# Quantised weights rebuilt from gathered table rows instead of selection matmuls

## The chip, the cores and the metric

The kernel runs on one core of a Trainium2 chip. The metric is the device time of one execution in microseconds (us), as the median of three runs. The engines are named PE (TensorE), DVE (VectorE), ACT (ScalarE), POOL (GpSimd) and SP (SyncE). Each works through its own queue of instructions in order; semaphores tie them together.

## The reference, cut to what matters

One transformer layer: a layer norm of x, then attention and a gated feed-forward net side by side, both on the normed x. x is (2, 1024, 1024), so there are 2048 tokens; 32 query heads share 8 key/value heads. The feed-forward weights are stored as 4-bit numbers with a scale and a zero point for each group of 128 input rows. `g_idx` names the group of each row.

```python
def _dequant(qw, qz, sc, g_idx):
    shifts = jnp.arange(8, dtype=jnp.uint32) * 4
    wq = qw[:, None, :] >> shifts[None, :, None] & NIB       # 8 weights in a word, along rows
    wq = wq.reshape(-1, qw.shape[1]).astype(jnp.float32)
    zq = qz[:, :, None] >> shifts[None, None, :] & NIB       # 8 zeros in a word, along columns
    zq = zq.reshape(qz.shape[0], -1).astype(jnp.float32) + 1.0
    return sc[g_idx] * (wq - zq[g_idx])
w_gu = _dequant(qweight_gu, qzeros_gu, scales_gu, g_idx_gu)      # 1024 x 5504
inter = jnp.einsum('bsh,hf->bsf', x, w_gu)
gate, up = (inter[..., :INTER], inter[..., INTER:])
h = jax.nn.silu(gate) * up
w_d = _dequant(qweight_down, qzeros_down, scales_down, g_idx_down)   # 2752 x 1024
return jnp.einsum('bsf,fh->bsh', h, w_d)
# around it: xn = layernorm(x); s = attention(xn); g = silu(ffn(xn)); out = x + s * g
```

## The kernel before

Three stages run one behind the other, and each engine has its list of work written out by hand for all three.

**First stage** (`project_qkv`, to about 290 us): the norm, the transpose of x, the projections to q, k and v. Beside it VectorE builds the tables for the weights of the feed-forward net: scales split into three bf16 parts, and zeros.

**Second stage** (`attend_and_expand`). It is a list of steps. Step k works on head k (64 heads: 2 sequences x 32) and on unit k of gate/up (88 units: 22 tiles of 128 hidden columns x 4 token blocks of 512). The last 24 units run without a head. A step has eight slots, i = 0 to 7. In each slot TensorE does: the scores of one key tile (`scores`), in six of the eight slots the scores again for a later pair of heads, of which only the row maxima are wanted (`pe_maxima`, tile `mx_ps`), the output products of the head before (`outputs`), and six matmuls of gate/up (`gate_up`).

VectorE masks and reduces `mx_ps` (`dve_maxima`); TensorE may write the next maxima only when the last were reduced, since `mx_ps` is one buffer. ScalarE takes the exponentials. GpSimd zeroes the part above the diagonal (`affine_select`, L1513) and forms the low halves of the probabilities, p minus its rounding (L1518), four pairs of tiles a head. All large products are made in split precision: a rounded part, and the rest.

**The rebuild of the weights** runs beside this in the same steps, one tile of 128 columns ahead of its use. A tile of gate/up has 8 rounds of 128x256, and a tile of down has 4 of 128x256. A round is a chain over four engines:

- TensorE multiplies a 0/1 selection by the scale and zero tables, so that each partition gets the scale and zero of its group, in `sz_ps` (`pe_rebuild`, L1093 for gate/up, L1098 for down).
- VectorE takes the 4-bit numbers out of the words (L1380, L1394), subtracts the zero (L1385, L1399), and multiplies by the scale into `wf` (L1403). `wf` has two buffers, and a round waits for the low half of the round before last.
- ScalarE rounds `wf` to fp16 (L1208, L1213).
- GpSimd forms the low half, `wf` minus the rounding (L1492, L1495).

The slots are 1 and 5 for gate/up, 3 and 7 for down (in the third and fourth unit of a tile). For each tile the scale and zero tables are also rebuilt, over ScalarE and GpSimd (`tables`: L1279 to L1297, L1538, L1544), and VectorE forms the selection for down (`select`: L1429 to L1440).

The gated activations: ScalarE takes silu of the gate, VectorE multiplies by up (L1454), ScalarE rounds (L1273), and GpSimd forms the low half of h (`hidden`, L1532). SyncE stores both.

**Third stage** (`finish`): the output projection of attention, the down product, and the sum with x. Its first pieces already run beside the last 24 units.

Of the kernel before, what the change touches and what calls it, by code (L numbers as in the profile page):

```python
# [8 lines left out]
ALU = mybir.AluOpType  # L9
# [31 lines left out]
HALF_NIB = NIB // 2  # L41
# [6 lines left out]
TABLE = 6  # L48
# [72 lines left out]
def load_scales(sp, z_d, scales_gu, zw, scw, gu_loaded, j, u):  # L121

    w = tile_width(j)
    for k in range(3):
        sp.dma_start(scw[32 * k:32 * k + G_GU, u, :, 0:w],
                     scales_gu.rearrange("g (h f) -> g h f", h=2)[:, :, j * P:j * P + w]).then_inc(gu_loaded[u], 16)
    for h in range(2):
        first = h * (INTER // NIB) + j * (P // NIB)
        sp.dma_start(zw[0:G_GU, u, :, h, 0:w // NIB], z_d[:, :, first:first + w // NIB]).then_inc(gu_loaded[u], 16)


# [7 lines left out]
def load_groups(sp, g_idx_d, idx, idx_loaded, j):  # L139

    w = tile_width(j)
    sp.dma_start(idx[:, 0:w],
                 g_idx_d.rearrange("(a i) -> a i", a=1)[:, bass.ds(j * P, w)].broadcast_to([64 + G_D, w])
                 ).then_inc(idx_loaded, 16)


def build_table(dve, step, first, part, raw, hold, rest, mid, words, zeros):

    rows = raw.shape[0]
    if part == 0:  # L150
        if not isinstance(first, int) or first >= 1:
            dve.wait_ge(step, first)
        dve.tensor_scalar(hold, raw, W_SCALE, None, ALU.mult).then_inc(step, 1)
        dve.wait_ge(step, first + 1)
        dve.scalar_tensor_tensor(rest, raw, W_SCALE, hold, ALU.mult, ALU.subtract).then_inc(step, 1)
    if part == 1:
        dve.wait_ge(step, first + 2)
        dve.tensor_copy(mid[64:rows], rest[64:rows]).then_inc(step, 1)
        dve.tensor_copy(hold[32:64], rest[32:64]).then_inc(step, 1)
    if part == 2:  # L160
        dve.wait_ge(step, first + 4)
        dve.tensor_tensor(hold[64:rows], rest[64:rows], mid[64:rows], ALU.subtract).then_inc(step, 1)
    if part == 3:
        dve.wait_ge(step, first + 5)
        for o in range(2):
            last = dve.tensor_copy(zeros.rearrange("g h (c o) -> g h c o", o=2)[:, :, :, o], words[:, o].bitcast(U8))
        last.then_inc(step, 1)
# [2294 lines left out]
```

## Time and profile before

| | |
|---|---|
| median of 3 runs | 2204.38 us (2203.75 to 2204.47) |
| span of the profiled execution | 2202.6 us |
| TensorE busy | 2179.7 us, 99% |
| VectorE busy | 1523.5 us, 69% |
| GpSimd busy | 1334.6 us, 61% |
| ScalarE busy | 1014.1 us, 46% |
| granted TensorE clock | 0.999 of full speed |

The span is the time from the first to the last instruction of the profiled execution; the three runs' own times are measured outside it, and the median lies 1.8 us above the span. That execution has no other time of its own. Busy shares are means over stages: in the attention stage GpSimd and VectorE are far busier than over the whole. Matmuls are pipelined, so their shown durations overlap; what one of them adds is read from the chain.

### The profile page before, as it was taken

What the parts mean: (1) busy time and instruction counts of PE and PEld (TensorE: products, weight loads), DVE (VectorE), ACT (ScalarE), POOL (GpSimd) and SP (SyncE); (2) the same over time, 40 slices, a digit from 0 to 9 for tenths busy, and PEclk for the clock granted to TensorE, in tenths of its full rate; (3) what the DMA queues carried; (4) which work ended last, traced back from release to release, by engine and by line L of the source; (5) the groups of instructions that cost most, each with busy time, mean ns of one, the idle gap of its engine ahead of it and who ended that gap; (6) DMA issues with size and microseconds to landing.
All of it is one profiled execution on the core that took longest, in us unless ns stands there. A gap on an engine that the chain in (4) does not pass through costs nothing.

```text
span 2202.6 us, 39253 instructions
## 1 busy us (share of the span) xinstructions
PE 2179.7 (99%) x14856; PEld 1106.4 (50%) x14856; DVE 1523.5 (69%) x2272; ACT 1014.1 (46%) x1918; POOL 1334.6 (61%) x1398
## 2 busy tenths in 40 slices
PE   7999999999999999999999999999999999999998
PEld 4555545555555555555555555444444444444443
DVE  5677767777777777777777773377858865555564
ACT  4333156666666666666666667344322221111211
POOL 4855588788878887888878888367620013332332
PEclk9999999999999999999999999999999999999999
DMA  6344212433243332333333333455359874333332
GB/s 206 99 109 101 48 33 59 74 64 59 63 76 76 68 51 71 71 73 69 59 66 66 74 52 61 72 164 172 101 163 327 277 262 149 110 110 110 110 116 89
DMA packets 296128, 230.01 MB, mean 104 GB/s; under 512 B 191664, under 2 KB 260782, under 8 KB 292868
## 3 DMA queue, kind: packets, MB, share of 16 engines
q1 hardware_dynamic: 295940, 227.51, 39.9%
q8 instruction: 117, 1.92, 0.4%
q14 instruction: 71, 0.58, 0.1%
HBM read 136.54 MB, written 90.78 MB: 103 GB/s over the span
## 4 chain that ended last, share of the span: by engine, by line
PE 97%; DVE 1%; ACT 1%; issue 1%; POOL 0%; DMA 0%; DVEq 0%; ACTq 0%; POOLq 0%
PE gu_ps L1183 39%; PE out_ps L1897 9%; PE qk_ps L726 9%; PE out_ps L1877 8%; PE mx_ps L1080 6%; PE sc_ps L1124 6%; PE dn_ps L1886 5%; PE dn_ps L1897 4%; PE o_ps L1146 4%; PE v_ps L709 2%; PE o_ps L1150 2%; PE sz_ps L1093 2%; PE sz_ps L1098 1%; PE tr_ps L695 1%; PE dn_ps L1889 1%
## 5 line engine op out<-in xcount | busy, mean ns | idle before, releaser
L1183 PE MATMUL gu_ps<-xT,wg 128*128 128x512 f16 x4128 | 983.7, 378 | 0.4 <-DVE h L1454 0.4
L1518 POOL TENSOR_TENSOR room<-room 128x1152 f16<-128x1152 f32 x256 | 539.2, 2106 | 40.7 <-ACT room L1232 27.8
L1183 PEld LDWEIGHTS gu_ps<-xT,wg 128*128 128x128 f16 x4128 | 367.7, 97 | 377.6 <-DVE h L1454 0.9
L1232 ACT ACTIVATE room<-sc_ps 128x512 f32<-128x512 f32 (+3 forms) x768 | 349.0, 489 | 369.1 <-PE sc_ps L1124 365.4
L2244 POOL TENSOR_TENSOR xT<-arena,xT 128x1024 f16<-128x1024 f32 x40 | 85.1, 2129 | 411.1 <-ACT xT L2012 411.1
L1513 POOL TENSOR_SCALAR_AFFINE_SELECT room<-room 128x128 f32<-128x128 f32 x512 | 143.8, 296 | 140.8 <-ACT room L1232 140.8
L1361 DVE TENSOR_REDUCE part<-mx_ps 128x2 f16<-128x1024 f32 x128 | 157.0, 1227 | 100.3 <-PE mx_ps L1080 100.2
L1361 DVE TENSOR_REDUCE shift<-mx_ps 128x2 f16<-128x1024 f32 (+3 forms) x256 | 212.8, 831 | 8.8
L726 PE MATMUL qk_ps<-xT,w 128*128 128x512 f16 x960 | 212.8, 379 | 0.0
L1124 PE MATMUL sc_ps<-arena 97*128 97x512 f16 (+3 forms) x768 | 209.7, 327 | 2.3 <-ACT room L1232 2.1
L1146 PE MATMUL o_ps<-arena,room 128*128 128x65 f16 x2240 | 191.1, 191 | 0.0
L1080 PE MATMUL mx_ps<-arena 96*128 96x512 f16 (+3 forms) x768 | 188.0, 325 | 0.6 <-DVE shift L1361 0.6
L1150 PE MATMUL o_ps<-arena,room 128*128 128x33 f16 x2304 | 184.0, 178 | 0.0
L1146 PEld LDWEIGHTS o_ps<-arena,room 128*128 128x128 bf16 x2240 | 160.7, 97 | 32.4
L1150 PEld LDWEIGHTS o_ps<-arena,room 128*128 128x128 f16 x2304 | 148.6, 96 | 37.6
L1877 PE MATMUL out_ps<-room,arena 128*128 128x512 f16 x768 | 165.9, 379 | 0.0
L1356 DVE TENSOR_TENSOR mx_ps<-mx_ps,maskb 128x256 f32<-128x256 f32 x256 | 109.8, 429 | 79.7 <-PE mx_ps L1080 75.2
L726 PEld LDWEIGHTS qk_ps<-xT,w 128*128 128x128 f16 x960 | 93.4, 98 | 107.9 <-issue 0.3
L2012 ACT ACTIVATE xT<-arena 128x1024 f16<-128x1024 f32 x40 | 42.3, 1057 | 224.9 <-DVE arena L2145 221.1
L1492 POOL TENSOR_TENSOR wg<-wf,wg 128x256 f16<-128x256 f32 (+1 forms) x176 | 125.7, 714 | 24.4 <-ACT wg L1208 24.3
L1532 POOL TENSOR_TENSOR hT<-h,hT 128x512 f16<-128x512 f32 (+1 forms) x88 | 104.4, 1186 | 57.1 <-ACT hT L1273 57.1
L1124 PEld LDWEIGHTS sc_ps<-arena 97*128 97x128 f16 x768 | 75.3, 98 | 104.9 <-ACT room L1232 22.0
(181 smaller groups left out, 3203.1 us busy)
## 6 DMA issues: line engine op xcount, KB each, us to landing
hidden_scratch<-hT SPq DMA_DIRECT2D x84, 256.0 KB, 3.0
o_scratch<-room SPq DMA_DIRECT2D x64, 260.0 KB, 9.7
room<-o_scratch SPq DMA_DIRECT2D x16, 1040.0 KB, 7.7
hT_in<-hidden_scratch SPq DMA_DIRECT2D x11, 1344.0 KB, 7.5
arena<-q_scratch SPq DMA_DIRECT2D x48, 256.0 KB, 3.8
stock<-in_qw_d SPq DMA_DIRECT2D x42, 256.0 KB
down_scratch<-wd SPq DMA_DIRECT2D x84, 128.0 KB, 2.8
xin<-in_x SPq DMA_DIRECT2D x16, 512.0 KB, 4.6
```

Of the source, the lines that this page charges most:

```text
L726: last = pe.matmul(qk_ps[bank_of(e)][:, :], w[:, wp, s, j * P:(j + 1) * P], xT[:, xp, s, tc * BANK:(tc + 1) * BANK], start=(s == 0 and k = ...
L1080: last = pe.matmul(mx_ps[:, e, 0:end - first], qT[0:STACK, u, q + e, t * P:(t + 1) * P], kT[0:STACK, u, first:end], start=True, stop=True)
L1124: last = pe.matmul(bank[:, 0:e - c], kT[0:STACK + 1, u, t * P:(t + 1) * P], qT[0:STACK + 1, u, q, c:e], start=True, stop=True)
L1146: pe.matmul(o_ps[:, c:c + VW], hi, vn[:, u, k, :], start=first, stop=False)
L1150: last = pe.matmul(o_ps[:, c:c + VH], lo, vn[:, u, k, 0:VH], start=False, stop=final)
L1183: last = pe.matmul(to[:, :], wg[:, u, wp, s, cols], xT[:, xp, s, tokens], start=(s == 0 and k == 0), stop=(s == KT - 1 and k == 2))
L1232: act.activation(probs[:, r % 2, START[t] + c:START[t] + e], sc_ps[n % SC_BANKS][:, 0:e - c], ACT.Exp, scale=float(1.0 / np.sqrt(HD))).the ...
L1361: dve.tensor_reduce(to, banks[:, :, 0:width], AX_X, ALU.max, negate=True).then_inc(mx_taken, 1)
L1513: pool.affine_select(out=block, in_=block, pattern=[[1, P]], compare_op=ALU.is_ge, fill=0.0, base=0, channel_multiplier=-1).then_inc(causa ...
L1518: pool.tensor_tensor(p_lo[:, r % 2, c], probs[:, r % 2, c], p_hi[:, r % 2, c], ALU.subtract).then_inc(lo_done, 1)
L1877: last = pe.matmul(out_ps[u][:, cols], aT[:, u, xp, s, :], w[:, wp, s, cols], start=(s == 0 and k == 0), stop=(s == KT - 1 and k == 2))
L1897: last = pe.matmul(to, stationary(hp, i), blocks[kind][:, wp, i, :], start=(first and i == 0 and k == 0), stop=(final and i == PAIRS - 1 a ...
```

## The change

The scale and zero of each weight row no longer come from a matmul. The first stage writes two tables to DRAM, one row for each group (`tab_gu`: for each tile 256 scales as 32-bit words, then 256 zeros as bytes; `tab_d` the same for the halves of down). GpSimd then fetches, by indirect DMA, for each of the 128 partitions the table row of its group, straight into SBUF (`own`, `own_d`). The table work in both stages, the selection, and `sz_ps` are gone. A round is twice as wide: 4 rounds of 128x512 for a tile of gate/up (slot 3), 2 of down (slot 7, third and fourth unit). `wf`, `dif` and the down buffer are single, and a round waits for the low half of the round just before. The low half of h moves from GpSimd to VectorE, to slot 3 behind the round.

```diff
+def gather_rows(pool, tab_gu, own, rows, gu_gathered, j, n):
+    for i in slots_of(n):
+        pool.indirect_dma_start(own[:, i, 0:row_width(j)], None, tab_gu,
+                                bass.IndirectOffsetOnAxis(ap=rows[:, i:i + 1], axis=0), element_offset=j * ROW
+                                ).then_inc(gu_gathered[n], 16)
+def gather_down(pool, tab_d, own_d, rows, dn_gathered, j, n):
     w = tile_width(j)
+    pool.indirect_dma_start(own_d[0:w, :], None, tab_d,
+                            bass.IndirectOffsetOnAxis(ap=rows[0:w, KT + j:KT + j + 1], axis=0),
+                            element_offset=n * ROW_D).then_inc(dn_gathered, 16)
...
+def rounds_in(t):
+    return [(3, "g", t)] + ([(7, "d", t - 2)] if t >= 2 else [])
...
-        wf = sb("wf", [P, 2, HALF], F32)
+        wf = sb("wf", [P, BANK], F32)
...
-        def pe_rebuild(pe, kind, n, j, u, number):
...
-                last = pe.matmul(sz_ps[:, :, 0:2 * w], rows, szt[:, u, :, :, 0:w], start=True, stop=True)
...
-                last = pe.matmul(sz_ps[0:w, :, :], sel[:, u, 0:w], szd[:, :, cols], start=True, stop=True)
...
-        def dve_rebuild(dve, kind, n, j, u, number, p):
+        def dve_rebuild(dve, kind, n, j, u, number):
-                dve.wait_ge(sz_ready, number + 1)
+                dve.wait_ge(gu_gathered[n], 32 * (j + 1))
...
-                dve.tensor_tensor(dif[:, cols].rearrange("p (h f) -> p h f", h=2), of_n,
-                                  sz_ps[:, 1, cols].rearrange("p (h f) -> p h f", h=2), ALU.subtract
-                                  ).then_inc(dif_done, 1)
+                dve.tensor_tensor(left.rearrange("p b (h f) -> p b h f", h=2), of_n,
+                                  zero.rearrange("p b (h f) -> p b h f", h=2), ALU.subtract).then_inc(dif_done, 1)
...
-            dve.scalar_tensor_tensor(wf[rows, p, cols], dif[rows, cols], 1.0, sz_ps[rows, 0, cols],
-                                     ALU.subtract, ALU.mult).then_inc(wf_done, 1)
+            if number >= 1:
+                dve.wait_ge(lo_half, number)
+            dve.scalar_tensor_tensor(to, left, W_SCALE, scale, ALU.mult, ALU.mult).then_inc(wf_done, 1)
...
+            def hidden(m, r):
...
+                dve.wait_ge(hhi_done, e + 1)
+                dve.tensor_tensor(hT[0:wt, q, 1, :], h[0:wt, q, :], hT[0:wt, q, 0, :], ALU.subtract
+                                  ).then_inc(hlo_done, 1)
...
+                    if i == 3:
+                        hidden(*at(m, r, -1, R))
...
-        def pool_low(pool, kind, n, j, u, number, p):
+        def pool_low(pool, kind, n, j, u, number):
+                pool.tensor_tensor(pair_of(wg[:, u, 1], n, wt), wf[:, 0:4 * wt].rearrange("p (b c) -> p b c", b=2),
+                                   pair_of(wg[:, u, 0], n, wt), ALU.subtract).then_inc(lo_half, 1)
+                if j + 1 < FTILES:
+                    gather_rows(pool, tab_gu, own, rows, gu_gathered, j + 1, n)
             else:
+                pool.tensor_tensor(wd[0:wt, 1, :], wf[0:wt, :], wd[0:wt, 0, :], ALU.subtract).then_inc(lo_half, 1)
+                if 2 * j + n + 1 < 2 * FTILES:
+                    gather_down(pool, tab_d, own_d, rows, dn_gathered, j + n, 1 - n)
```

In the first stage SyncE builds the tables with ten DMAs (`build_scales`, `build_zeros`), and VectorE splits the zeros and clamps the row numbers; GpSimd starts the first gathers in the third token block.

**VectorE, about the middle of the second stage, before.** `mx_ps` and `part`, `shift` are the maxima, `stock<-stock` the rebuild in SBUF, a round of gate/up is two rows after its nibble pass (L1380).

```order
L1361 TENSOR_REDUCE part<-mx_ps 128x2
L1380 TENSOR_SCALAR stock<-stock 128x256
L1385 TENSOR_TENSOR stock<-stock,sz_ps 128x256
L1403 SCALAR_TENSOR_TENSOR wf<-stock,sz_ps 128x256
L1356 TENSOR_TENSOR mx_ps<-mx_ps,maskb 128x2x128
L1361 TENSOR_REDUCE shift<-mx_ps 128x2
L1429 TENSOR_SCALAR stock<-stock 85x128
L1356 TENSOR_TENSOR mx_ps<-mx_ps,maskb 128x2x128
L1361 TENSOR_REDUCE shift<-mx_ps 128x2
L1361 TENSOR_REDUCE part<-mx_ps 128x2
L1380 TENSOR_SCALAR stock<-stock 128x256
L1385 TENSOR_TENSOR stock<-stock,sz_ps 128x256
```

**The same place after.**

```order
L1284 STREAM_TRANSPOSE shT<-shift 128x32
L1293 TENSOR_SCALAR stock<-stock 128x256
L1304 TENSOR_TENSOR stock<-stock 128x512
L1321 SCALAR_TENSOR_TENSOR wf<-stock 128x512
L1358 TENSOR_TENSOR hT<-h,hT 128x512
L1271 TENSOR_TENSOR mx_ps<-mx_ps,maskb 128x2x128
L1276 TENSOR_REDUCE shift<-mx_ps 128x2
L1276 TENSOR_REDUCE part<-mx_ps 128x2
L1271 TENSOR_TENSOR mx_ps<-mx_ps,maskb 128x2x128
L1276 TENSOR_REDUCE shift<-mx_ps 128x2
L1349 SCALAR_TENSOR_TENSOR h<-gu_ps,h 128x512
L1271 TENSOR_TENSOR mx_ps<-mx_ps,maskb 128x2x128
```

Two rounds of 256 columns at two places (each behind one of the maxima groups, reading `sz_ps`) have become one of 512 columns without `sz_ps`, and the low half of h (L1358) stands right behind it, ahead of the next maxima.

**GpSimd, one head's step in the middle of the second stage, before.** `room<-room` is the work on probabilities.

```order
L1513 AFFINE_SELECT room<-room 128x128 x2
L1518 TENSOR_TENSOR room<-room 128x1152
L1532 TENSOR_TENSOR hT<-h,hT 128x512
L1513 AFFINE_SELECT room<-room 128x128 x2
L1518 TENSOR_TENSOR room<-room 128x1152
L1492 TENSOR_TENSOR wg<-wf,wg 128x256
L1513 AFFINE_SELECT room<-room 128x128 x2
L1518 TENSOR_TENSOR room<-room 128x1152
L1495 TENSOR_TENSOR wd<-wf,wd 128x256
L1513 AFFINE_SELECT room<-room 128x128 x2
L1518 TENSOR_TENSOR room<-room 128x1152
L1492 TENSOR_TENSOR wg<-wf,wg 128x256
```

**GpSimd, the same place after.**

```order
L1421 AFFINE_SELECT room<-room 128x128 x2
L1426 TENSOR_TENSOR room<-room 128x1152
L1402 TENSOR_TENSOR wd<-wf,wd 128x512
L150 DMA stock<-table_down_scratch,rows 128x640
L1421 AFFINE_SELECT room<-room 128x128 x2
L1426 TENSOR_TENSOR room<-room 128x1152
L1421 AFFINE_SELECT room<-room 128x128 x2
L1426 TENSOR_TENSOR room<-room 128x1152
L1397 TENSOR_TENSOR wg<-wf,wg 128x2x256
L142 DMA stock<-table_scratch,rows 128x320 x2
L1421 AFFINE_SELECT room<-room 128x128 x2
L1426 TENSOR_TENSOR room<-room 128x1152
```

The low half of h is gone from behind the first pair, three of the four weight low halves have become two of double width, and behind each stands the DMA (two for gate/up) that fetches the rows for later.

## Rows read from the trace of the kernel before

**Rows 1.** the page, part 4: the chain that ended last, by engine

```profile
PE 97%; DVE 1%; ACT 1%; issue 1%; POOL 0%; DMA 0%; DVEq 0%; ACTq 0%; POOLq 0%
```

**Rows 2.** busy time by stage: us, then each engine's busy us, clock, DMA

```profile
290.00:1385.00 1095.00, 1092.34 (x9442) 583.90 (x9441) 816.10 (x1297) 713.84 (x1459) 893.46 (x1062) 1.00 0.34 64
1385.00:1640.00 255.00, 254.43 (x1202) 116.36 (x1201) 168.02 (x276) 86.69 (x174) 142.24 (x135) 1.00 0.49 133
```

**Rows 3.** the same by stage, for line L1093 alone

```profile
0.00:290.00 290.00, 3.05 (x8) 1.16 (x8) 1.00 0.41 110
290.00:1385.00 1095.00, 49.00 (x129) 18.63 (x129) 1.00 0.34 64
1385.00:1640.00 255.00, 14.12 (x39) 5.61 (x39) 1.00 0.49 133
```

**Rows 4.** the same by stage, for line L1098 alone

```profile
290.00:1385.00 1095.00, 24.33 (x64) 6.15 (x64) 1.00 0.34 64
1385.00:1640.00 255.00, 9.23 (x24) 2.38 (x24) 1.00 0.49 133
```

**Rows 5.** the chain in order of time: start us, us, what

```profile
1007.20 0.22 PE sz_ps L1093
```

**Rows 6.** line L1246: duration ns min/median/max, first and last start us

```profile
L1246 ACT ACTIVATE room<-o_ps x64: 188/204/210, 324.0 to 1390.1; 128x33 f32<-128x33 f32 x64
```

**Rows 7.** GpSimd's groups, 290 to 1385 us: busy us, mean ns, idle before

```profile
L1518 POOL TENSOR_TENSOR room<-room 128x1152 f16<-128x1152 f32 x256 | 539.2, 2106 | 40.7 <-ACT room L1232 27.8 <-POOL room L1513 0.3
L1513 POOL TENSOR_SCALAR_AFFINE_SELECT room<-room 128x128 f32<-128x128 f32 x512 | 143.8, 296 | 140.8 <-ACT room L1232 140.8
L1492 POOL TENSOR_TENSOR wg<-wf,wg 128x256 f16<-128x256 f32 x130 | 87.1, 670 | 0.0
L1532 POOL TENSOR_TENSOR hT<-h,hT 128x512 f16<-128x512 f32 x64 | 74.3, 1161 | 17.0 <-ACT hT L1273 17.0
L1495 POOL TENSOR_TENSOR wd<-wf,wd 128x256 f16<-128x256 f32 x64 | 45.1, 704 | 0.0
L1544 POOL TENSOR_TENSOR stock<-stock 72x256 bf16<-72x256 f32 x16 | 10.7, 667 | 0.0
```

**Rows 8.** SyncE's issues of line L1735: duration ns min/median/max

```profile
L1735 SPq DMA_DIRECT2D room<-down_scratch x32: 530/608/1029, 1434.0 to 1749.4; - x32
```

**Rows 9.** three lines of VectorE: duration ns min/median/max

```profile
L1433 DVE TENSOR_TENSOR stock<-stock x22: 222/951/1111, 304.9 to 1602.4; 85x128 f32<-85x128 f32 x21, 85x64 f32<-85x64 f32 x1
L1394 DVE TENSOR_SCALAR stock<-stock,lanes x88: 342/1112/1623, 329.3 to 1622.5; 128x256 uint32<-128x256 uint32 x84, 64x256 uint32<-64x256 uint32 x4
L2126 DVE TENSOR_TENSOR room<-room x10: 691/692/693, 1638.0 to 1772.6; 128x512 f32<-128x512 f32 x10
```

**Rows 10.** the timeline: start us, us, engine, operation

```profile
1503.72 1.15 POOL L1532 TENSOR_TENSOR hT<-h,hT 128x512 f16<-128x512 f32 x1 [0.81 <-ACT hT L1273]
1503.85 1.57 DVE L2102 TENSOR_TENSOR room<-room 128x512 f32<-128x512 f16 x1
1504.83 1.61 POOL L2232 TENSOR_TENSOR arena<-room 128x512 f16<-128x512 f16 x1
```

**Rows 11.** the timeline of VectorE, two parts of one head's step

```profile
1011.11 1.18 DVE L1394 TENSOR_SCALAR stock<-stock,lanes 128x256 uint32<-128x256 uint32 x1
1014.22 0.43 DVE L1356 TENSOR_TENSOR mx_ps<-mx_ps,maskb 128x256 f32<-128x256 f32 x1 [1.01 <-PE mx_ps L1080]
1014.69 0.96 DVE L1361 TENSOR_REDUCE shift<-mx_ps 128x2 f16<-128x768 f32 x1
...
1019.83 1.11 DVE L1394 TENSOR_SCALAR stock<-stock,lanes 128x256 uint32<-128x256 uint32 x1
1022.34 0.69 DVE L1454 SCALAR_TENSOR_TENSOR h<-gu_ps,h 128x512 f32<-128x512 f32 x1 [0.34 <-PE gu_ps L1183]
```

**Rows 12.** the timeline of TensorE in the same step

```profile
1016.03 0.59 PE L1080 MATMUL mx_ps<-arena 96*128 96x512 f16 x2
```

**Rows 13.** VectorE's groups, 290 to 1385 us: busy us, mean ns, idle before

```profile
L1380 DVE TENSOR_SCALAR stock<-stock 128x256 uint32<-128x256 uint32 x34 | 29.9, 879 | 0.0
```

More of the change, by code:

```diff
@@ new lines, in split_zeros, with select @@
+                last.then_inc(zeros_split, 1)
+                dve.wait_ge(zeros_split, 1)
+                for o in range(2):
+                    last = dve.tensor_scalar(zn.rearrange("p (c o) -> p c o", o=2)[:, :, o], zs[:, o, :].bitcast(U8),
+                                             1.0, None, ALU.add)
+                last.then_inc(zeros_ready, 1)
+            def select(part):
+                for first, end, groups in ((0, KT, G_GU), (KT, KT + FTILES, G_D)):
+                    if part == 0:
+                        dve.wait_ge(gi_loaded, 64)
+                        last = dve.tensor_scalar(idf[:, first:end], idx[:, first:end], 0.0, float(groups),
+                                                 ALU.is_lt, ALU.mult)
+                    if part == 1:
+                        dve.wait_ge(selecting, 1)
+                        last = dve.tensor_tensor(idg[:, first:end], idf[:, first:end], idx[:, first:end], ALU.add)
+                    if part == 2:
+                        dve.wait_ge(selecting, 2)
+                        dve.tensor_scalar(rows[:, first:end], idg[:, first:end], 0.0, float(groups - 1),
+                                          ALU.max, ALU.min).then_inc(rows_ready, 1)
+                if part < 2:
+                    last.then_inc(selecting, 1)
@@ L862, in attend_and_expand @@
         ht_stored = [sem(f"ht_stored{i}") for i in range(2)]
-        wd_stored = [sem(f"wd_stored{i}") for i in range(2)]
+        wd_stored = sem("wd_stored")
         def head(m, r):
@@ L878, in unit, with rounds @@
             return 2 * m + r // TC, r // TC % 2, r % TC
-        def halves(m, r):
-            if isinstance(m, int) and not -TC <= R * m + r < NU:
+        def rounds(m, r):
+            if not -TC <= R * m + r < NU:
                 return []
@@ L911, in rebuild_ahead @@
         def rebuild_ahead(j):
-            return j - 1 if 1 <= j <= KT else None
+            return j // 2 if j in (1, 3, 5, 7) else None
         def chunks_to(t):
@@ L975, in store_down @@
             def store_down(m, r):
-                for slot, kind, c, j, u, n, _ in halves(m, r):
+                for slot, kind, c, j, u, n in rounds(m, r):
                     if kind == "d":
@@ L1104, in tensor_ahead @@
                 pe_maxima(pe, *maxima_ahead(j, half))
-            n = rebuild_ahead(j)
-            if half and n is not None:
-                pe_rebuild(pe, "g", n, 0, 0, n)
         def tensor(pe):
@@ L1190, in step @@
                     scores(m, r, i)
-                    for slot, kind, n, j, u, number, _ in halves(m, r):
-                        if slot == i:
-                            pe_rebuild(pe, kind, n, j, u, number)
                     if maxima_at(m, r, i):
@@ L1249, in highs @@
             def highs(m, r, at_slot):
-                for slot, kind, n, j, u, number, p in halves(m, r):
+                for slot, kind, n, j, u, number in rounds(m, r):
                     if slot == at_slot:
-                        act_high(act, kind, n, j, u, number, p)
+                        act_high(act, kind, n, j, u, number)
             def gated(m, r):
```

518 lines of the change are left out of this document (179 added, 339 removed).

## The prediction, made before the changed kernel had run

> **What bounds the kernel now.** I read the page first. The chain that ended last is TensorE for 97% of the span, so nearly all of the span is matmuls in a row, not waits [rows 1]. So a thing counts only if it shortens the row of matmuls, or makes TensorE wait. The second view was the busy time by stage. The attention stage, 290 to 1385 us, has TensorE full, VectorE at 75% (816.10 of 1095) and GpSimd at 82% (893.46 of 1095). Behind it, to 1640 us, gate and up run without attention, with VectorE at 66% [rows 2]. The third view was the two lines of matmuls that the change deletes, by stage [rows 3, 4]: 8 of L1093 before the stage, 129 + 64 in it and 39 + 24 behind it, 264 in all. On the chain one of them takes 0.22 us [rows 5]. The fourth was the length of a head's step: 64 copies of a head's sums start from 324.0 to 1390.1 us, so a step takes 1066.1 / 63 = 16.92 us [rows 6]. Then I looked at what GpSimd and VectorE have left in such a step, since all that is added lands on them.
>
> **TensorE: what goes.** 264 matmuls x 0.217 us (the 0.22 of the row) = 57.3 us: 41.9 in the attention stage (0.65 a step, 64 steps), 13.7 behind it, 1.7 ahead. If nothing else comes late, that is the gain, and a step is 16.27 us.
>
> **GpSimd: what a step costs.** It is busy 893.46 / 64 = 13.96 us a step [rows 2]. Out go the eight low halves of gate/up and four of down a tile (87.1 + 45.1 us), the low half of the activations (74.3) and two table steps of 10.7 each, of which one row stands [rows 7]: 227.9 / 64 = 3.56, so 10.40 stay. In come four low halves of gate/up and two of down a tile, 1.5 a step, each 128x512; the activations' own low half has that size and takes 1.16 us [rows 7]: 1.74, together 12.14. Then come the indirect DMAs: 2 in each of four gate/up rounds and 1 in each of two down rounds, 10 a tile of four steps, 2.5 a step. No row of this trace has GpSimd issuing any DMA. The nearest rows are SyncE's issues, which run up to 1.03 us and have a median of 0.61 [rows 8]; as a bound above I take 2.1 us, the longest regular operation that GpSimd has in this stage (L1518 [rows 7]), and as a bound below 0.5, SyncE's cheapest. I take 1.2 us, near SyncE's dearest issue, because this instruction also reads 128 row numbers and writes an address for each: 3.0 us a step (1.3 to 5.3).
>
> The Trainium skill (DMA: Bandwidth & Descriptors, section Latency and other measured facts) puts the first byte of a DMA from this queue at about 1 us, and lays that to the engine writing the descriptors. By it the gathers would be 2.5 us a step; no run here shows it yet.
>
> What the gathers deliver is not late by itself: each is issued a whole tile ahead (gate/up) or half a step to a step ahead (down) of its reader.
>
> **VectorE: dearer forms.** All subtractions and multiplications of the rebuild had one operand in PSUM. Now both are in SBUF, and the low half of the activations comes on top: 1.5 + 1.5 + 1 = 4 operations of 128x512 a step, each with two SBUF inputs. Alone such a one takes 0.69 us. But next to a busy GpSimd these forms wait: the 85x128 add of L1433 takes 0.22 us at best and 0.95 in the median, the shift and mask of L1394 0.34 at best and 1.11 in the median, while L2126, which runs where GpSimd is idle, is 0.69 to the nanosecond [rows 9]. The timeline shows why. L2102 begins at 1503.85, while GpSimd is in an operation that ends at 1504.87, and ends 0.55 us after that; GpSimd's next one then takes 1.61 us where the one of the same size before it took 1.15 [rows 10]. So each stands behind the other's running operation. I price it at 0.6 us for VectorE and 0.45 for GpSimd each time.
>
> The rule is in the Trainium skill (SBUF — State Buffer, section Who interferes with whom): a VectorE instruction with two SBUF inputs and a GpSimd instruction that reads SBUF exclude each other for their whole length, and one with an input in PSUM is not touched. The trace agrees (0.95 against 0.22 us). It speaks against just this change.
>
> Where does that bite? In order, VectorE has maxima in slots 0 to 2 and 4 to 6 of a head's step, and TensorE writes the next maxima only when the last were reduced. The gate/up round and the activations' low half now stand together in slot 3. Before, a group that began at 1011.11 could last until the maxima of 1014.22 came, 3.1 us, and these ended at 1015.65 where TensorE needed them at 1016.03: 0.4 more. Two deleted matmuls of 0.22 take that away again: room 3.1 us [rows 11, 12]. The new group is 3 x (0.69 + 0.6) + 0.47 for the nibble pass (34 of 0.879 over 64 steps [rows 13]) = 4.3 us: TensorE waits 1.2 a step. Without the locks it is 2.5 and fits. In slot 7 of every second step the down round (a 512-wide shift of about 1.1, then 2 x 1.29 = 3.7) has from 1019.83 to 1022.34, less 0.22, or 2.3 us before the gate product is due: 1.4 in half of the steps, 0.7 on average. TensorE's step by this count is 16.27 + 1.2 + 0.7 = 18.2 us. Also, the result wf is now single: each round waits for GpSimd's low half of the round before, which is in time only as long as GpSimd is.
>
> GpSimd's count gives 12.14 + 3.0 + 4 x 0.45 = 16.9 us of work, plus what it must wait for exponentials; it waited 140.8 / 64 = 2.2 us a step [rows 7], and I keep 0.9: 17.8.
>
> **The sum.** The two engines ask for 18.2 and 17.8; I take 18.0 a step. The stage gets 64 x (18.0 - 16.92) = 69.1 us longer. Behind it a unit has room on VectorE (66%), so the 13.7 saved there stay saved, as do the 1.7 ahead. Nothing is added at the start that TensorE would see: the row numbers and the tables in DRAM are built some ten units before the first gather, the new DMAs are a few of SyncE's 0.5 us issues (one is of 4-byte pieces, for which no row has a price; up to 5 us of SyncE would still be hidden by x tiles loaded ahead), and VectorE loses the table building there. The last stage from 1640 us is not touched. So 2202.6 + 69.1 - 13.7 - 1.7 = 2256.3; the median of the runs is 1.8 above the span of the profile, hence 2258.
>
> **The rivals.**
> - TensorE stays the bound. For it: the groups fit without the locks (2.5 in 3.1 us), GpSimd still waits 2.2 us a step, and a gather at SyncE's median of 0.6 would be 1.5 a step. Against it: the medians of L1433 and L1394, which met the lock in most of their executions. Time: 2204.4 - 57.3 = 2147, and up to 2165 with small waits.
> - Half of the locks. Gathers at about 0.6, half of the stalls (0.95): GpSimd 12.14 + 1.5 + 1.8 + 0.9 = 16.3, TensorE 17.2. Then + 18 - 15.4: 2207. This case lies on both sides of no change.
> - GpSimd becomes the bound outright. This rival also ends slower, by one mechanism: with a gather at 2.1 us, GpSimd needs 12.14 + 5.25 + 1.8 + 0.9 = 20.1 a step, every low half of probabilities and weights comes late, and TensorE waits for them: 64 x 3.2 - 15.4 = + 189: 2394. It decides from 1.3 us a gather on, where GpSimd's count passes 18.
> - Of these the first ends on the other side of my forecast; it decides if a two-input operation waits under 0.2 us on average and a gather costs under 1.2.
>
> **Chances.** The forecast with its like (2230 to 2300): 0.45. TensorE the bound: 0.22. Half of the locks: 0.15. GpSimd outright: 0.18. Faster is the first rival and half of the second less a little for the middle: 0.28. Within 0.2% (4.4 us, about what a measurement of this kernel can tell from no change): 0.04. Slower: 0.68. The range 2150 to 2350 leaves out most of GpSimd outright and a little of the first rival, some 0.2; the likeliest case's own is 2230 to 2300.
>
> **What would show it.** Right: a step of about 18 us between the copies of sums; the mean of the two rebuild lines and of the activations' low half on VectorE at 1.2 to 1.4 us; TensorE idle before the maxima, released by VectorE's reductions; GpSimd waiting less for ScalarE than 2.2 us a step; both sz_ps lines gone. Wrong: these operations at 0.7 us and TensorE still full in the stage (first rival); or TensorE waiting for GpSimd's low halves of the probabilities, with 4 us or more between a low half of weights and the operation behind its two gathers, where 1.2 us each would make it 2.4 (last rival). The forecast fails as a whole if VectorE gets its turn between GpSimd's operations without TensorE noticing.

## The result, and the profile after

The changed kernel takes 2270.2 us (median of 4 runs, 2265.9 to 2274.3), the one before 2204.3 us (4 runs). The ratio is 1.0299, 95% interval 1.0284 to 1.0313: slower by 66 us, where the prediction had 54. The profiled execution has a span of 2272.6 us; it is the slowest of the four (2274.3 us), so what is read from it lies some 4 us above the median. The page, its line of busy times and its chain by engine [rows 1]:

```profile
PE 2152.8 (95%) x14592; PEld 1075.9 (47%) x14592; DVE 1536.8 (68%) x1936; ACT 952.9 (42%) x1646; POOL 1446.1 (64%) x1357
PE 63%; DVE 22%; issue 7%; ACT 3%; POOL 2%; DMA 2%; SPq 0%; DVEq 0%; ACTq 0%; POOLq 0%
```

TensorE has 264 matmuls less and is busy 26.9 us less, but the span is 70 us longer: it no longer carries the chain alone. VectorE has a fifth of it (22%). The step first. The line that copies a head's sums, with its first and last start [rows 6]:

```profile
L1202 ACT ACTIVATE room<-o_ps x64: 189/204/219, 328.7 to 1461.1; 128x33 f32<-128x33 f32 x64
```

(1461.1 - 328.7) / 63 = 17.97 us a step, against 16.92 before and 18.0 forecast. Next the waits of the kernel before that end at VectorE's maxima (us in total, times, longest):

```profile
PEld mx_ps L1080 <- DVE shift L1361: 27.8, 93, 0.8
PE mx_ps L1080 <- DVE shift L1361: 0.6, 2, 0.4
```

The same two of the changed kernel, then its wait for the gate product, and GpSimd's waits for the exponentials:

```profile
PEld mx_ps L1054 <- DVE shift L1276: 135.3, 109, 3.1
PE mx_ps L1054 <- DVE shift L1276: 86.4, 94, 2.7
PE gu_ps L1137 <- DVE h L1349: 9.0, 3, 4.0
POOL room L1421 <- ACT room L1188: 99.6, 65, 2.5
POOL room L1426 <- ACT room L1188: 22.9, 83, 0.6
```

The letters PEld stand for TensorE's loads of weights, which run ahead of the matmuls. TensorE's idle time before the maxima went from 0.6 to 86.4 us. The three waits for the gate product all lie behind the attention stage. GpSimd waits for ScalarE in both kernels (122.5 us now, 168.6 in [rows 7]), so it is not the bound. In three stretches of the changed kernel (the attention stage, the steps between the first and last copy of sums, and all behind them) the busy times are, after the length of the stretch and in the order TensorE, its weight loads, VectorE, ScalarE, GpSimd, then the granted clock and the DMA's share and GB/s:

```profile
290.00:1456.00 1166.00, 1074.61 (x9239) 560.19 (x9238) 832.17 (x1067) 667.37 (x1248) 991.11 (x1027) 0.99 0.46 86
328.70:1461.10 1132.40, 1047.14 (x9074) 547.35 (x9073) 807.84 (x1033) 649.24 (x1216) 961.47 (x996) 0.99 0.46 87
1461.10:2272.60 811.50, 796.47 (x3668) 359.40 (x3666) 524.68 (x575) 187.84 (x264) 265.94 (x185) 0.99 0.53 168
```

A step is 16.62 us of busy TensorE and 1.35 of idle. VectorE's groups of the rebuild in the attention stage (the last number before the bar is the mean in ns):

```profile
L1321 DVE SCALAR_TENSOR_TENSOR wf<-stock 128x512 f32<-128x512 f32 x96 | 93.4, 973 | 22.4 <-POOL wg L1397 12.3 <-POOL wd L1402 6.9
L1304 DVE TENSOR_TENSOR stock<-stock 128x512 f32<-128x512 uint8 x65 | 70.2, 1081 | 1.2
L1358 DVE TENSOR_TENSOR hT<-h,hT 128x512 f16<-128x512 f32 x63 | 51.2, 813 | 2.7 <-ACT hT L1229 2.7
L1315 DVE TENSOR_TENSOR stock<-stock 128x512 f32<-128x512 uint32 x32 | 47.2, 1476 | 3.3 <-DMA stock<-table_down_scratch,rows 2.2
L1293 DVE TENSOR_SCALAR stock<-stock 128x256 uint32<-128x256 uint32 x33 | 22.5, 683 | 0.0
```

The first four are the operations that the prediction priced. With nothing on GpSimd beside them each takes 0.68 to 0.69 us, as did the operation of this size in [rows 9]. The extra is 0.28, 0.39, 0.13 and 0.78 us in the mean, where the prediction had 0.6 for all. The two lines of gathers on GpSimd (ns, min/median/max):

```profile
L142 POOL DMA_INDIRECT stock<-table_scratch,rows x176: 942/958/1765, 185.0 to 1626.2; - x176
L150 POOL DMA_INDIRECT stock<-table_down_scratch,rows x44: 903/1233/1767, 211.1 to 1690.6; - x44
```

Both effects stand side by side in one stretch of the timeline, VectorE and GpSimd (start us, us):

```profile
1008.57 1.16 POOL L1402 TENSOR_TENSOR wd<-wf,wd 128x512 f16<-128x512 f32 x1
1008.81 1.47 DVE L1304 TENSOR_TENSOR stock<-stock 128x512 f32<-128x512 uint8 x1
1009.88 1.24 POOL L150 DMA_INDIRECT stock<-table_down_scratch,rows  x1
1010.31 0.69 DVE L1321 SCALAR_TENSOR_TENSOR wf<-stock 128x512 f32<-128x512 f32 x1
```

The subtraction L1304 waits inside its own duration until GpSimd's low half is through (1009.73), and ends 0.55 us later. The multiply L1321, which also has two inputs in SBUF, starts in the middle of a gather and takes its undisturbed 0.69. So GpSimd's arithmetic holds VectorE up, and its issuing of an indirect DMA doesn't. One case could be chance, but from 290 to 1710 us 89 executions of the four lines lie beside gathers alone, 74 of them the multiply, and none takes more than 0.77 us; beside arithmetic the same lines take up to 3.29.

### The profile page after: what moved, and what is told of

Its sections match the earlier page's. It is cut to its first block, busy times and chain, and to the rows that moved or that the text cites. A ratio compares the mean times of both kernels' runs of the same rounds, so it can differ in the third digit from the quotient of the medians.

```text
span 2272.6 us, 37684 instructions
## 1 busy us (share of the span) xinstructions
PE 2152.8 (95%) x14592; PEld 1075.9 (47%) x14592; DVE 1536.8 (68%) x1936; ACT 952.9 (42%) x1646; POOL 1446.1 (64%) x1357
## 4 chain that ended last, share of the span: by engine, by line
PE 63%; DVE 22%; issue 7%; ACT 3%; POOL 2%; DMA 2%; SPq 0%; DVEq 0%; ACTq 0%; POOLq 0%
PE gu_ps L1137 18%; PE out_ps L1771 9%; PE qk_ps L717 8%; PE out_ps L1751 7%; DVE shift L1276 5%; PE dn_ps L1760 5%; PE mx_ps L1054 4%; PE dn_ps L1771 4%; DVE mx_ps L1271 3%; DVE stock L1304 3%; PE sc_ps L1078 2%; PE o_ps L1100 2%; DVE stock L1315 2%; PE v_ps L700 2%; DVE hT L1358 2%
## 5 line engine op out<-in xcount | busy, mean ns | idle before, releaser
L1426 POOL TENSOR_TENSOR room<-room 128x1152 f16<-128x1152 f32 x256 | 546.4, 2135 | 38.0 <-ACT room L1188 22.9
L1054 PE MATMUL mx_ps<-arena 96*128 96x512 f16 (+3 forms) x768 | 189.7, 328 | 86.6 <-DVE shift L1276 86.4
L1421 POOL TENSOR_SCALAR_AFFINE_SELECT room<-room 128x128 f32<-128x128 f32 x512 | 167.0, 343 | 103.1 <-ACT room L1188 99.6
L142 POOL DMA_INDIRECT stock<-table_scratch,rows x176 | 180.9, 1028 | 39.9 <-issue 28.2
L1321 DVE SCALAR_TENSOR_TENSOR wf<-stock 128x512 f32<-128x512 f32 (+1 forms) x132 | 128.7, 975 | 34.6 <-POOL wg L1397 18.1
L1054 PEld LDWEIGHTS mx_ps<-arena 96*128 96x128 f16 x768 | 64.6, 99 | 182.4 <-DVE shift L1276 135.3
```

The source lines that it names most:

```text
L142: pool.indirect_dma_start(own[:, i, 0:row_width(j)], None, tab_gu, bass.IndirectOffsetOnAxis(ap=rows[:, i:i + 1], axis=0), element_offset= ...
L1054: last = pe.matmul(mx_ps[:, e, 0:end - first], qT[0:STACK, u, q + e, t * P:(t + 1) * P], kT[0:STACK, u, first:end], start=True, stop=True)
L1426: pool.tensor_tensor(p_lo[:, r % 2, c], probs[:, r % 2, c], p_hi[:, r % 2, c], ALU.subtract).then_inc(lo_done, 1)
```

## The experiments

All stand beside runs of the kernel before on the same chip (2203.95 to 2204.04 us). "Step" is the spacing of the copies of sums, "behind" the span from the last of them to the end, "idle" TensorE's wait for VectorE ahead of the maxima, "busy" TensorE's busy time in all. All but the first and before_hidden_dve have the same 14592 matmuls; where their busy time is above 2137, part of them ran at the lower clock.

| kernel | us | ratio, interval | step | behind | idle | busy |
|---|---|---|---|---|---|---|
| before | 2204.3 | | 16.92 | 812.5 | 0.6 | 2179.7 |
| changed | 2270.2 | 1.0299 (1.0284 to 1.0313) | 17.97 | 811.5 | 86.4 | 2152.8 |
| hidden_pool | 2259.5 | 1.0248 (1.0231 to 1.0265) | 17.66 | 822.1 | 68.8 | 2144.4 |
| gather_once | 2242.9 | 1.0177 (1.0160 to 1.0194) | 17.77 | 797.7 | 80.4 | 2137.0 |
| dif_psum | 2231.9 | 1.0129 (1.0112 to 1.0145) | 17.47 | 803.5 | 60.1 | 2140.5 |
| before_hidden_dve | 2244.2 | 1.0181 (1.0164 to 1.0198) | 17.53 | 814.4 | 31.7 | 2186.6 |
| short_low | 2188.2 | 0.9923 (0.9906 to 0.9939) | 16.65 | 809.2 | 9.8 | 2141.7 |
| hidden_pool_dif_psum | 2239.1 | 1.0156 (1.0139 to 1.0173) | 17.43 | 814.5 | 57.7 | 2141.9 |
| hidden_late_dif_psum | 2296.9 | 1.0423 (1.0406 to 1.0441) | 18.46 | 802.3 | 37.7 | 2164.2 |
| wf_two_dif_psum | 2239.1 | 1.0150 (1.0128 to 1.0172) | 17.53 | 807.0 | 59.3 | 2148.0 |
| late_sent_first | 2242.3 | 1.0171 (1.0154 to 1.0188) | 17.73 | 800.0 | 59.6 | 2155.6 |
| gather_once_short_low | 2172.2 | 0.9856 (0.9839 to 0.9872) | 16.65 | 797.7 | 8.7 | 2137.0 |
| gather_once_dif_psum | 2205.1 | 1.0005 (0.9995 to 1.0014) | 17.18 | 797.7 | 41.9 | 2137.1 |

**1. The low half of the activations back on GpSimd** (hidden_pool), in its place behind the first pair of a head, and gone from VectorE.

```diff
             def step(m, r):
                 low(m, r, 0)
                 lows(*at(m, r, -1, R), 7)
+                hidden(*at(m, r, -1, R))
```

> The changed kernel with the low half of h back on GpSimd, behind the first pair of probabilities as before; all else as changed. Theory L (VectorE's groups between two maxima are too long, lengthened by waits for GpSimd's running operation): the group in slot 3 loses 0.83 us, TensorE's waits for VectorE's reductions fall by a third to a half, 2225 to 2245 us. Rival G (GpSimd is full): it gets 1.16 us more in each of 64 steps, so 2310 to 2345 us.

2259.5 us: neither. TensorE's idle time ahead of the maxima falls by a fifth, to 68.8 us. The steps give 20 us back, and the part behind the stage loses 11 of them.

**2. Each table row fetched only for the first tile** (gather_once).

```diff
-                if j + 1 < FTILES:
-                    gather_rows(pool, tab_gu, own, rows, gu_gathered, j + 1, n)
-                dve.wait_ge(gu_gathered[n], 32 * (j + 1))
+                dve.wait_ge(gu_gathered[n], 32)
```

> The changed kernel, which fetches its table rows for the first tile alone and uses them for all 22 (the weights it rebuilds are not the reference's). GpSimd loses 2.5 indirect DMAs of 1.03 to 1.23 us a step. Theory L: VectorE still stands behind GpSimd's operations, and without the DMAs there are fewer stretches in which it does not, so the time falls little, 2235 to 2265 us. Rival G: GpSimd has 2.7 us a step free, TensorE is the bound again, 2145 to 2170 us.

2242.9 us, in the range of theory L. The gathers cost 27 us, 13.8 of them behind the stage, which now takes 797.7 us. Inside the stage the locks (what VectorE loses by standing behind GpSimd's running operation) only move. VectorE's groups there:

```profile
L1358 DVE TENSOR_TENSOR hT<-h,hT 128x512 f16<-128x512 f32 x63 | 104.6, 1660 | 0.7 <-ACT hT L1229 0.7
L1321 DVE SCALAR_TENSOR_TENSOR wf<-stock 128x512 f32<-128x512 f32 x96 | 68.2, 711 | 18.1 <-POOL wg L1397 11.1 <-POOL wd L1400 3.8
L1304 DVE TENSOR_TENSOR stock<-stock 128x512 f32<-128x512 uint8 x65 | 50.4, 775 | 1.2
```

Subtraction and multiply are nearly free of them, but the low half of the activations, L1358, doubled, from 813 to 1660 ns. The sum of the three is 3.15 us, against 2.87 with gathers.

**3. The difference in the freed bank of PSUM** (dif_psum), so that the subtraction of down and all multiplies have only one input in SBUF.

```diff
+        dif = bank("dif_ps", [P, BANK], F32)
```

> The changed kernel with the difference (4-bit number minus zero) in the PSUM bank that the change freed, so that the multiply by the scale, and the down round's subtraction, read only one operand from SBUF. Nothing else moves, and GpSimd has the same work. Theory L: L1315 falls from 1.37 us to about 0.7, L1321 from 0.99 to about 0.7; the down group is 1 us shorter, the gate/up group 0.3: 2225 to 2250 us. Rival G: no change, 2262 to 2275 us.

2231.9 us, in the range of theory L: 38 us back. The two relieved lines in the changed kernel (ns, min/median/max):

```profile
L1321 DVE SCALAR_TENSOR_TENSOR wf<-stock x132: 425/693/3032, 239.1 to 1695.3; 128x512 f32<-128x512 f32 x126, 128x256 f32<-128x256 f32 x4, 64x512 f32<-64x512 f32 x2
L1315 DVE TENSOR_TENSOR stock<-stock x44: 682/1527/3295, 343.7 to 1694.6; 128x512 f32<-128x512 uint32 x42, 64x512 f32<-64x512 uint32 x2
```

And in this one:

```profile
L1322 DVE SCALAR_TENSOR_TENSOR wf<-dif_ps,stock x132: 423/691/693, 238.9 to 1652.3; 128x512 f32<-128x512 f32 x126, 128x256 f32<-128x256 f32 x4, 64x512 f32<-64x512 f32 x2
L1316 DVE TENSOR_TENSOR dif_ps<-dif_ps,stock x44: 692/700/700, 340.6 to 1651.6; 128x512 f32<-128x512 uint32 x42, 64x512 f32<-64x512 uint32 x2
```

Not one of the 132 + 44 = 176 is disturbed: none takes more than 700 ns. The Trainium skill (SBUF — State Buffer, section Who interferes with whom) says that a VectorE instruction with at most one SBUF input doesn't contend with GpSimd, outside its two-port modes. These rows agree.

**4. The kernel before, with only the low half of the activations moved from GpSimd to VectorE's slot 3** (before_hidden_dve).

```diff
+                    if i == 3:
+                        hidden(*at(m, r, -1, R))
```

> The kernel before with only the low half of h moved from GpSimd to VectorE, slot 3. Theory L: the group in slot 3 was at most 2.1 us (down round) in a room of 3.5; with 0.8 to 1.3 more it just fits, 2200 to 2212 us. Rival H (this move is what costs the 66 us): 2250 us or more.

2244.2 us: the expectation that it would just fit was wrong, and the rival's 2250 was not reached. This one move costs 40 us, 38 of them in the steps. VectorE and GpSimd in one of them:

```profile
1037.91 2.11 POOL L1529 TENSOR_TENSOR room<-room 128x1152 f16<-128x1152 f32 x1 [0.27 <-ACT room L1232]
1038.03 2.54 DVE L1463 TENSOR_TENSOR hT<-h,hT 128x512 f16<-128x512 f32 x1
```

A 0.68 us operation starts 0.12 us after GpSimd's low half of the probabilities and lasts 2.54. It does so often: its mean in the stage is 1562 ns.

**5. GpSimd's low half of the probabilities cut to 16 of up to 1152 columns** from the third head on (short_low), the changed kernel otherwise. GpSimd's longest operation is gone, and all others stay.

```diff
+                if head(m, r) >= 2:
+                    c = slice(c.start, c.start + 16)
```

> The changed kernel in which GpSimd's operation on the probabilities, 128x1152 and 2.1 us four times a step, is only 16 columns wide from the third head on (the rest of those low halves stays as it was, so attention is not the reference's). VectorE's and TensorE's instructions are the same, and so are the DMAs. Theory L: the long waits in L1304, L1315, L1321 and L1358 go, each near 0.7 to 0.8 us, the groups fit between the maxima, 2150 to 2175 us. Rival I (the groups are too long even without waits for GpSimd): the means fall, but TensorE still waits 0.5 us and more a step, 2190 to 2230 us.

2188.2 us: 82 us back, and faster than before by 0.8%. The means of the four operations are 680 to 731 ns in the stage. The time lies between the two ranges: the means fell as theory L said, but the step stops at 16.65 and doesn't reach 16.27. This edit also relieves GpSimd of work (966.9 us busy against 1446.1), so by itself it can't tell the locks from GpSimd's load. Run 3 can, since GpSimd's work is the same there, and run 8 shows that VectorE's waits for GpSimd's low halves before the multiply cost nothing.

**6. Both 1 and 3** (hidden_pool_dif_psum).

> The changed kernel with both: the low half of h back on GpSimd, and the difference in the freed PSUM bank. Alone they gave 11 and 38 us. Theory L: the group in slot 3 is now nibbles, one subtraction that may wait, and one multiply that may not, about 2.3 us in a room of 3.1: if GpSimd has the time, 2165 to 2200 us. Rival G (GpSimd is then full, at 16.4 us of work in a step that would take 16.3): 2215 to 2235 us.

2239.1 us, 7 slower than 3 alone and 4 above rival G's range: with the low half of h, GpSimd waits for ScalarE's exponentials only 46 us in all, and the multiply waits 50.4 us for GpSimd's low halves of gate/up (29.2 in run 3). The move costs something on either engine.

**7. With 3, the low half of the activations in slot 7 where no down round stands** (hidden_late_dif_psum).

```diff
-                    if i == 3:
+                    if i == (7 if r % TC < 2 and exists(m, r) else 3):
```

> The changed kernel with the difference in PSUM, and the low half of h on VectorE but in slot 7 in the two units of a tile that have no down round there (slot 3 in the other two). Theory L: half of the steps have no group of three any more; of the about 75 us of waits left half goes, 2190 to 2215 us. Rival S (it is the sum of VectorE's time that counts, not its place): no change from 2232, within 6 us.

2296.9 us: 65 slower than 3 alone and 82 above the expected range. TensorE's waits have a new line, for its weight loads and its matmuls:

```profile
PEld sc_ps L1079 <- DMA arena<-shT: 70.3, 16, 5.1
PE sc_ps L1079 <- DMA arena<-shT: 62.8, 15, 4.6
```

SyncE stores the activations before it sends the shifts of the next heads' maxima. If it waits for the late low half, it keeps the shifts back, and TensorE's scores need them. Run 10 tests that. TensorE is also busy 23.7 us longer than in run 3 with the same matmuls, at a mean clock of 0.987 against 0.998.

**8. With 3, two buffers for wf** (wf_two_dif_psum; a round waits for the low half of the round before last).

```diff
-        wf = sb("wf", [P, BANK], F32)
+        wf2 = sb("wf", [P, 2, BANK], F32)
...
-            if number >= 1:
-                dve.wait_ge(lo_half, number)
+            if number >= 2:
+                dve.wait_ge(lo_half, number - 1)
```

> The changed kernel with the difference in PSUM and wf in two buffers, so that a round waits for the low half of the round before last, as in the kernel before. Theory L: VectorE stood idle before L1322 for 45 us in the run with the difference in PSUM, most of it on GpSimd's low halves; part of that is behind the attention stage; 2215 to 2230 us. Rival: it is hidden anyway, 2229 to 2235 us.

2239.1 us, above both ranges. VectorE's 41.8 us of waiting for GpSimd before the multiply are gone, and the time didn't fall. It rose by 7, and TensorE is busy 7.5 us longer for the same matmuls, at a clock of 0.995 against 0.998; its wait ahead of the maxima stayed (59.3 against 60.1). The coupling by the single wf that the prediction named costs nothing here.

**9. Both 2 and 5** (gather_once_short_low).

> The changed kernel with GpSimd's low half of the probabilities cut to 16 columns from the third head on, and each table row fetched only for the first tile (outputs are not the reference's). Theory L: beside short locks the gathers do little in the stage; what keeps the step at 16.65 us instead of 16.27 is the length of the wide rounds in slots 3 and 7. Then the step stays at 16.55 to 16.65 and only the part behind the stage gets its 12 us back: 2168 to 2178. Rival D: the gathers' own time and traffic make the rest: step 16.3, time 2145 to 2158.

2172.2 us, as theory L said. The line of the copies of sums, and TensorE (first busy number) in the stretch between them:

```profile
L1202 ACT ACTIVATE room<-o_ps x64: 188/203/218, 324.0 to 1372.8; 128x33 f32<-128x33 f32 x64
324.00:1372.80 1048.80, 1039.01 (x9075) 1.00 0.35 65
```

The step stays at 16.65: 16.49 busy and 0.16 idle. The kernel before has 1064.15 / 63 = 16.89 busy. So the deleted matmuls are worth 0.40 us of busy time a step, not 0.65.

**10. Run 7, but SyncE sends the shifts first** (late_sent_first).

```diff
+                if r % 2:
+                    send_shift(sp, *at(m, r, 1, R))
                 store_hidden(*at(m, r, -1, R))
                 store_down(*at(m, r, -1, R))
-                if r % 2:
-                    send_shift(sp, *at(m, r, 1, R))
```

> The kernel with dif in PSUM and the activations' low half in slot 7 of the units without a down round, and in SyncE's list the send of the maxima's shifts now stands ahead of the store of the activations. Theory Q: the 65 us that the late low half cost came from SyncE's queue alone, whose store of the activations held up the shifts. Then TensorE waits for the DMA of the shifts under 10 us in all (133 before this edit), waits for VectorE ahead of the maxima about 78 us (108 with the low half in slot 3), and the time is 2195 to 2215. Rival S: the new place of the low half costs by itself, behind the gate product in slot 7, or the shifts are late for another reason: over 2235.

2242.3 us. The mechanism of theory Q is shown: no wait for the shifts is left, and 55 of the 65 us are back. Its time was wrong, and rival S's range holds: the waits ahead of the maxima are 114.4 us for the weight loads and 59.6 for the matmuls, as with slot 3 (109.2 and 60.1). They had been smaller in run 7, perhaps because TensorE came late anyway. In the stage the low half now takes 1452 ns in the mean, where in run 3 it took 984. What is left over against run 3, 10 us, isn't in those waits but in the clock: up to 1700 us TensorE drops to half clock 11 times, against twice in run 3, and TensorE is busy 15.1 us longer for the same matmuls.

**11. Both 2 and 3** (gather_once_dif_psum).

> The changed kernel with dif in the freed PSUM bank and each table row fetched only for the first tile (outputs are not the reference's). By itself the one edit gave 38 us and the other 27. Theory A: they act on different waits (one on VectorE's locks, the other behind the stage and on GpSimd's load), so the gains add: 2200 to 2212. Rival C: both shorten the same wait in slot 3, and the second gives only its 13 us behind the stage: 2215 to 2225.

2205.1 us, as theory A said: by the medians the gains add (2270.2 - 27.3 - 38.3 = 2204.6). By place they don't, so that agreement is partly chance. In the steps the two edits give 50.1 us together, where alone they gave 13.0 and 32.0. Behind the stage they give 13.8 together, where alone they gave 13.8 and 8.0: there either edit relieves the same waits.

## Where the prediction was right, and where it wasn't

**The bound and the mechanism: right.** TensorE waits ahead of the maxima, released by VectorE's reductions. The cause is that VectorE's two-input operations stand behind GpSimd's: 38 us came back when most of them lost one SBUF input (run 3), and 82 when GpSimd's longest operation was cut short (run 5). GpSimd waits for ScalarE less than before (1.9 us a step; the 2.2 of the prediction is one of two waits in [rows 7], which are 2.6 together), the gathers take 0.96 and 1.23 us in the median (1.2 forecast), and both sz_ps lines are gone. One of the signs didn't come: the means of the rebuild lines and of the low half were to be 1.2 to 1.4 us, and are 0.97, 1.08 and 0.81 (1.48 for the subtraction of down).

**The path in slot 7: wrong.** The down round was to make the gate product late. In the attention stage TensorE never waits for that product. What the round delays are the maxima behind it, as in this step (VectorE, then TensorE):

```profile
1017.64 1.53 DVE L1315 TENSOR_TENSOR stock<-stock 128x512 f32<-128x512 uint32 x1
1019.81 0.68 DVE L1349 SCALAR_TENSOR_TENSOR h<-gu_ps,h 128x512 f32<-128x512 f32 x1
1021.89 0.61 PE L1054 MATMUL mx_ps<-arena 96*128 96x512 f16 x2 [0.47 <-DVE shift L1276]
```

In the four steps from 968 to 1040 us TensorE's waits behind slot 3 are 2.07, 0.75 and 0.80 us, or 0.9 a step (forecast 1.2), and those behind slot 7 are 1.32, 0.47 and 0.17 (the last without a down round), or 0.5 (forecast 0.7).

The Trainium skill (DMA: Bandwidth & Descriptors, section Latency and other measured facts) gives about 1 us to the first byte. No row shows the first byte; that issuing keeps GpSimd for 0.96 us in the median is near it, while the rows themselves land 4.1 us after the issue in the median. The Trainium skill also says (SBUF — State Buffer, section Who interferes with whom), as inferred, that a `tensor_tensor` takes only the shared read interface while the generation of descriptors needs the write interface. The 0.69 us of L1321, another form with two SBUF inputs, beside a gather at 1009.88 agrees. The prediction hadn't used it and had priced all four operations alike.

**The step, 18.0 against 17.97: two of its terms were wrong in opposite directions, and that the sum came out to 0.03 us is partly luck.** The 18.0 lies between the 18.2 of TensorE's count and the 17.8 of GpSimd's, and GpSimd isn't what bounds the step. TensorE's own count was 0.23 too high.

- The saving in the attention stage was sized at 0.65 us a step. Runs 9 and before differ by 0.40 of busy time. The step that failed is "264 matmuls x 0.217": behind the stage it holds (805.91 - 791.59 = 14.3 us of busy time for 62 matmuls, 0.23 each, between the kernel before and run 2); in the steps each of the 189 gave 0.13. Why is open. TensorE's loads of weights wait 52.4 us for VectorE there in run 9, against 27.8 before, but in run 2 they wait 129.8 us and its steps have the same busy time (1039.03 against 1039.01).
- The wait was sized at 1.9 us (1.2 in slot 3, 0.7 in slot 7) and is 1.35. The stall per operation was set at 0.6 us; the table of means above gives less for three of four. For the multiply the reason is that a gather often stands beside it (74 of its 122 full-width executions) where the prediction saw a long operation. The group of slot 3 is 2.87 + 0.35 for the nibble pass = 3.2 us, where 4.3 was forecast. A mean hides the tail: L1321 has 693 ns in the median of the whole run and 3032 at most, and the longest cost most: of the 5.6 us that TensorE waits in those four steps, 2.07 come behind one multiply that took 2.48. Besides, the lower clock that follows some of these waits (below) adds 8.1 us over the steps, 0.13 each, for which the prediction had no term.

**GpSimd: over by some 1.4 us.** Forecast 16.9 us of work a step, measured 991.11 / 64 = 15.5. The gathers are 2.6 a step (131.5 + 38.0 in the stage) where 3.0 was forecast; what is left for its own locks is 0.7, and the 1.8 was too much. It waits 1.9 for ScalarE, where 0.9 was forecast. In the 17.8 these two errors offset each other in part.

**Behind the stage: wrong, and this is the miss.** The prediction kept 13.7 us there and argued it from VectorE's 66% busy. It got 1.0. In the same stretch of run 2, without gathers, the saving is all there:

```profile
1443.50:2241.20 797.70, 791.59 (x3668) 358.69 (x3666) 504.00 (x575) 186.90 (x264) 222.14 (x141) 1.00 0.51 159
```

Against it the changed kernel has 8.9 us more idle (15.0 against 6.1) and 4.9 more busy, together 13.8. Most of the idle time is two waits of TensorE for the gate product, 3.99 and 3.63 us. Here is the first, with all three engines:

```profile
1528.95 3.67 DVE L1367 SCALAR_TENSOR_TENSOR room<-room 128x1024 f16<-128x1024 f32 x1
1529.27 1.16 POOL L2106 TENSOR_TENSOR arena<-room 128x512 f16<-128x512 f16 x1
1530.38 1.15 POOL L1402 TENSOR_TENSOR wd<-wf,wd 128x512 f16<-128x512 f32 x1
1532.54 0.68 DVE L1349 SCALAR_TENSOR_TENSOR h<-gu_ps,h 128x512 f32<-128x512 f32 x1
1533.28 1.03 PE L1137 MATMUL gu_ps<-xT,wg 128*128 128x512 f16 x2 [3.99 <-DVE h L1349]
```

The product stands in VectorE's list behind a piece of the last stage (L1367) which meets two GpSimd operations in a row and takes 3.67 us; its median is 1.22. An average load of 66% said nothing about that queue. Without gathers this wait of TensorE doesn't occur, and L1367 takes 2.18 us at most (run 2); with short operations in the heads, but gathers, most of the loss stays (809.2, run 5). Whether it is the gathers' time on GpSimd or their share of the DMA queues is open: the chain of waits of the changed kernel holds a store of 10.40 us and a load of 8.30, begun 43 and 26 us before that wait of TensorE, which would speak for the queues.

```profile
1486.04 10.40 DMA down_scratch<-wd
1503.31 8.30 DMA room<-down_scratch
```

The prediction also held that what the gathers deliver is not late by itself. Three times it was, once in the attention stage (2.2 us) and twice behind it (8.4 and 3.1):

```profile
DVE stock L1315 <- DMA stock<-table_down_scratch,rows: 13.7, 3, 8.4
```

The longest ended at 1494.09, ahead of the wait above; whether it led to it no run shows.

**Ahead: wrong by 6 us.** The first copy of sums comes at 328.7, not at 322.3 (324.0 less 1.7). One wait of 2.72 us at 320.4 and the slow clock behind it are part of that. Without gathers it comes at 324.1, so even then the 1.7 us aren't saved.

Added up on the spans: steps + 66.3, behind - 1.0, ahead + 4.7, together 70.0. The forecast was 69.1, - 13.7 and - 1.7.

**The rivals.** "TensorE stays the bound" fell with the 86.4 us of waits, and run 9 is above its 2147 to 2165 too: even with no long lock and no gathers the kernel takes 2172. "Half of the locks" had the means about right (0.3 us, not 0.6), but not the time: 2207 against 2270. "GpSimd outright" fell with GpSimd's wait for ScalarE, and TensorE has no wait for GpSimd's low halves.

## What the runs showed of the chip

**A wait of TensorE can cost more than its length.** One step of the changed kernel, VectorE, GpSimd and TensorE:

```profile
461.55 2.23 POOL L1426 TENSOR_TENSOR room<-room 128x1152 f16<-128x1152 f32 x1 [0.28 <-ACT room L1188]
461.85 2.48 DVE L1321 SCALAR_TENSOR_TENSOR wf<-stock 128x512 f32<-128x512 f32 x1
465.40 1.23 DVE L1276 TENSOR_REDUCE shift<-mx_ps 128x2 f16<-128x1024 f32 x1
466.69 0.60 PE L1054 MATMUL mx_ps<-arena 96*128 96x512 f16 x2 [2.07 <-DVE shift L1276]
```

Five stretches from there (start:end, us, TensorE's busy us, its count, the granted clock, then the DMA share and GB/s):

```profile
463.50:466.50 3.00, 1.12 (x6) 1.00 0.04 9
466.50:468.00 1.50, 1.31 (x17) 1.00 0.83 159
468.00:469.50 1.50, 1.50 (x6) 0.55 0.08 12
469.50:471.00 1.50, 1.50 (x14) 0.50 0.23 29
471.00:472.50 1.50, 1.50 (x7) 0.81 0.65 178
```

A multiply of 0.69 us was held for 2.48; TensorE stood for 2.07; then, already working again, it ran at 0.50, 1.2 GHz instead of 2.4, for some three microseconds. It isn't so each time. Of 14 waits of 2.02 to 2.07 us in the attention stage five have this sequel and nine have none, as two stretches of 20 us show, the first with the wait before 394.36 and the second with the one before 466.69:

```profile
380.00:400.00 20.00, 17.76 (x155) 1.00 0.18 45
460.00:480.00 20.00, 17.93 (x145) 0.91 0.19 44
```

The three longer waits of the changed kernel, 2.72, 3.63 and 3.99 us, all have it, and the idle stretch of 1.32 us before the matmul at 1004.10 has not. What decides between equal waits no run shows. Between 300 and 1720 us the changed kernel has 8 stretches of 20 us with a granted clock of 0.91 or less, and the kernel before none. Its TensorE is busy 2152.8 us, where runs 2, 9 and 11, with the same matmuls and a mean clock of 0.999 to 1.000, have 2137.0 to 2137.1. That is 15.8 us, 4.9 behind the last copy of sums, and about half of the 31 us by which the span of run 2 is the shorter. The prediction counted waits and no clock.

**An idle-looking queue can be the path.** SyncE is idle most of the time, yet the order of two of its entries is worth 55 us (runs 7 and 10), because it waits inside the first before it comes to the second.

## What to carry to other kernels

Moving an operand from PSUM to SBUF, or one 0.7 us operation to another engine, is not priced by its duration alone: look at what GpSimd is doing at that very slot, and count the worst meeting against the room until the next maxima (one such move cost 40 us, an operand put back into PSUM gave 38 us). Read the queue around each consumer, not an engine's load, before you book a saving in a stage. And where a wait makes TensorE stand for two microseconds or more, look at the granted clock behind it, and compare TensorE's busy time between runs with the same matmuls.
